# Keyed layer by tiles of 128 tokens, with VectorE multiplying straight from PSUM

### What is the reference?

```python
q = hidden_states @ Wq.T
q = jnp.transpose(q.reshape(b, t, 2, HEADS, RDIM // 2), (2, 0, 1, 3, 4))
sim = jnp.einsum('pbthn,hkpn->pbthk', q, keys)
sx, ix = jax.lax.top_k(sim[0], TOPK)
sy, iy = jax.lax.top_k(sim[1], TOPK)
all_scores = (sx[..., :, None] + sy[..., None, :]).reshape(b, t, HEADS, TOPK * TOPK)
all_indices = (ix[..., :, None] * NUM_KEYS + iy[..., None, :]).reshape(b, t, HEADS, TOPK * TOPK)
scores, pk = jax.lax.top_k(all_scores, TOPK)
indices = jnp.take_along_axis(all_indices, pk, axis=-1)
w = jnp.einsum('btd,bthkd->bthk', hidden_states, down_embed[indices])
w = jax.nn.silu(w) * jax.nn.softmax(scores, axis=-1)
experts_states = jnp.einsum('bthk,bthkd->btd', w, up_embed[indices])
mlp = jax.nn.silu(hidden_states @ Wg.T) * (hidden_states @ Wu.T) @ Wd.T
return mlp + experts_states
```

### Which lines change?

A turn takes 128 tokens instead of 256: all buffers of the picks are halved, and there are 16 turns instead of 8. `acts` gets two buffers, and the copy `g` of the placing products is gone: VectorE multiplies `acts` with `g_ps` in PSUM, 512 columns at a time. TensorE transposes and scores the next tile between the down and the placing products, and no longer after the placing products. VectorE normalises the next tile in the middle of its picks. A down fill is four blocks of 128 columns instead of two of 256. GpSimd forms the one-hot rows of picks 16 to 31 of each tile, VectorE those of 0 to 15.

```diff
-        acts = mem.sbuf("acts", [P, DOWN_BLOCKS, S])
-        g = mem.sbuf("g", [P, EXPERT_BLOCKS, S])
+        acts = mem.sbuf("acts", [P, 2, DOWN_BLOCKS, P])
...
-        d_ps = mem.psum("d_ps", [P, 2, 2, S])
+        d_ps = mem.psum("d_ps", [P, 2, FILL_BLOCKS, P])
...
-        FILLS = DOWN_BLOCKS // 2
-        GATE_FILL = EXPERT_BLOCKS // 2
-        GF = TB * PICKS // BANK_GROUPS
+        FILLS = DOWN_BLOCKS // FILL_BLOCKS
+        GF = PICKS // BANK_GROUPS
...
-            with engine.Fori(1, B // 2 - 1) as i:
+            with engine.Fori(1, NT // 2 - 1) as i:
...
-                    for group in range(PICKS):
-                        last_one = nc.gpsimd.tensor_scalar(out=ones_y[:, j, 1, group, :], in0=iota[:],
-                                                           scalar1=y_t[:, 1, group:group + 1], scalar2=None, op0=ALU.is_equal)
+                    for group in range(FIRST_PICKS, PICKS):
+                        last_one = nc.gpsimd.tensor_scalar(out=ones_y[:, j, group, :], in0=iota[:],
+                                                           scalar1=y_t[:, group:group + 1], scalar2=None, op0=ALU.is_equal)
                     last_one.then_inc(ones_1_ready, 1)
 
             turns(pool, turn)
...
             pe.wait_ge(fold_ready, 1)
             def turn(t, j, ahead, now, before, last_):
                 if last_:
-                    pe.wait_ge(w_ready, (t - 1) * 2)
+                    pe.wait_ge(w_ready, t - 1)
+                    pe.wait_ge(g_read, (t - 1) * GF)
                     need(pe, x_ready, t - 2)
-                    for n in range(TB):
-                        for c in range(UP_BLOCKS):
-                            last = nc.tensor.matmul(y_ps[:, n * D:(n + 1) * D], acts[:, c, n * P:(n + 1) * P], up[:, c, :],
-                                                    start=c == 0, stop=c == UP_BLOCKS - 1)
+                    for c in range(UP_BLOCKS):
+                        last = nc.tensor.matmul(y_ps[:, 0:D], acts[:, j, c, :], up[:, c, :],
+                                                start=c == 0, stop=c == UP_BLOCKS - 1)
                     last.then_inc(y_done, 1)
                 if isinstance(t, int) and t == 1:
                     pe.wait_ge(const_in, 32)
                 if before:
                     for n in range(FILLS):
                         need(pe, d_ready, (t - 1) * FILLS + n - 1)
-                        for c in range(2):
-                            last = nc.tensor.matmul(d_ps[:, n % 2, c, :], down[:, n * 2 + c, :], xn_t[:, 1 - j, :],
+                        for c in range(FILL_BLOCKS):
+                            last = nc.tensor.matmul(d_ps[:, n % 2, c, :], down[:, n * FILL_BLOCKS + c, :], xn_t[:, 1 - j, :],
                                                     start=True, stop=True)
                         last.then_inc(d_done, 1)
+                if ahead:
+                    pe.wait_ge(nb.ready, t + 2)
+                    need(pe, xt_ready, t + 1)
+                    nc.tensor.transpose(xt_ps[:, 0:P], xn[:], ident[:]).then_inc(xt_done, 1)
+                    pe.wait_ge(xt_ready, t + 2)
+                    for p in range(2):
+                        need(pe, sim_ready, (t + 1) * 2 + p - 1)
+                        nc.tensor.matmul(sim_ps[:, p, :], xn_t[:, 1 - j, :], folded[:, p, :],
+                                         start=True, stop=True).then_inc(sim_done, 1)
+                if before:
                     pe.wait_ge(by_token_ready, t)
                     pe.wait_ge(ones_ready, t)
                     pe.wait_ge(ones_1_ready, t)
                     for f in range(GF):
-                        need(pe, g_ready, (t - 1) * GF + f - 1)
+                        need(pe, g_read, (t - 1) * GF + f - 1)
                         for u in range(BANK_GROUPS):
-                            n, group = f // (GF // TB), f % (GF // TB) * BANK_GROUPS + u
-                            last = nc.tensor.matmul(g_ps[:, f % 2, u], ones_y[:, 1 - j, n, group, :],
-                                                    by_token[:, 1 - j, n, group], start=True, stop=True)
+                            group = f * BANK_GROUPS + u
+                            last = nc.tensor.matmul(g_ps[:, f % 2, u], ones_y[:, 1 - j, group, :],
+                                                    by_token[:, 1 - j, group], start=True, stop=True)
                         last.then_inc(g_done, 1)
-                if ahead:
-                    pe.wait_ge(nb.ready, t + 2)
-                    need(pe, xt_ready, t + 1)
-                    for n in range(TB):
-                        last = nc.tensor.transpose(xt_ps[:, n * P:(n + 1) * P], xn[:, n, :], ident[:])
-                    last.then_inc(xt_done, 1)
-                    pe.wait_ge(xt_ready, t + 2)
-                    for n in range(TB):
-                        for p in range(2):
-                            need(pe, sim_ready, (t + 1) * 4 + n * 2 + p - 1)
-                            nc.tensor.matmul(sim_ps[:, p, :], xn_t[:, 1 - j, n * P:(n + 1) * P], folded[:, p, :],
-                                             start=True, stop=True).then_inc(sim_done, 1)
 
             turns(pe, turn)
 
...
 
             def turn(t, j, ahead, now, before, last_):
                 if before:
-                    need(act, y_done, t - 1)
+                    need(act, y_done, t - 2)
                     for n in range(FILLS):
                         act.wait_ge(d_done, (t - 1) * FILLS + n + 1)
-                        nc.scalar.activation(acts[:, n * 2:n * 2 + 2, :], d_ps[:, n % 2],
-                                             ACT.Silu if n < UP_BLOCKS // 2 else ACT.Copy).then_inc(d_ready, 1)
+                        nc.scalar.activation(acts[:, 1 - j, n * FILL_BLOCKS:(n + 1) * FILL_BLOCKS, :], d_ps[:, n % 2],
+                                             ACT.Silu if n < UP_BLOCKS // FILL_BLOCKS else ACT.Copy).then_inc(d_ready, 1)
                 if now:
                     act.wait_ge(gap_ready, t + 1)
                     need(act, spread_ready, t)
                     nc.scalar.activation(ex[:], gap[:], ACT.Exp).then_inc(exp_ready, 1)
-                if before:
-                    need(act, w_ready, (t - 1) * 2)
-                    for f in range(GF):
-                        n, k = f // (GF // TB), f % (GF // TB)
-                        act.wait_ge(g_done, (t - 1) * GF + f + 1)
-                        nc.scalar.activation(
-                            g[:, :, n * P:(n + 1) * P].rearrange("p r (q g) -> p g q r", q=Q4)[:, k * BANK_GROUPS:(k + 1) * BANK_GROUPS],
-                            g_ps[:, f % 2], ACT.Copy).then_inc(g_ready, 1)
                 if ahead:
                     act.wait_ge(xt_done, t + 2)
                     need(act, d_done, t * FILLS)
-                    nc.scalar.activation(xn_t[:, 1 - j, :], xt_ps[:, 0:S], ACT.Copy).then_inc(xt_ready, 1)
+                    nc.scalar.activation(xn_t[:, 1 - j, :], xt_ps[:, 0:P], ACT.Copy).then_inc(xt_ready, 1)
                     need(act, gap_ready, t + 1)
-                    for n in range(TB):
-                        for p in range(2):
-                            act.wait_ge(sim_done, (t + 1) * 4 + n * 2 + p + 1)
-                            nc.scalar.activation(sim[:, p, n], sim_ps[:, p, :].rearrange("p (h k) -> p h k", h=PH),
-                                                 ACT.Copy).then_inc(sim_ready, 1)
+                    for p in range(2):
+                        act.wait_ge(sim_done, (t + 1) * 2 + p + 1)
+                        nc.scalar.activation(sim[:, p], sim_ps[:, p, :].rearrange("p (h k) -> p h k", h=PH),
+                                             ACT.Copy).then_inc(sim_ready, 1)
                 if now:
                     if isinstance(t, int) and t == 0:
                         act.wait_ge(const_set, 1)
                     act.wait_ge(spread_ready, t + 1)
                     need(act, g_done, (t - 1) * GF)
-                    for n in range(TB):
-                        for q in range(Q4):
-                            rows = slice(q * PICKS, (q + 1) * PICKS)
-                            last = nc.scalar.activation(by_token[rows, j, n, :, q, :],
-                                                        spread_t[rows, n].rearrange("p r g -> p g r"), ACT.Copy)
+                    for q in range(Q4):
+                        rows = slice(q * PICKS, (q + 1) * PICKS)
+                        last = nc.scalar.activation(by_token[rows, j, :, q, :],
+                                                    spread_t[rows].rearrange("p r g -> p g r"), ACT.Copy)
                     last.then_inc(by_token_ready, 1)
 
             turns(act, turn)
         @block.vector
...
+            def normalise(t):
+
+                dve.wait_ge(nb.rstd_ready, t * 2 + 4)
+                need(dve, xt_done, t + 1)
+                nc.vector.tensor_scalar(out=xn[:], in0=x[:, bass.ds(t + 1, 1), :],
```

(131 more changed lines are left out.)

### Where does the old version spend its time?

The page is one execution under the profiler, slowest core; times in us unless marked ns, Lnnn a source line. Parts: engine busy times, 40 slices in busy tenths (PEclk is TensorE's granted clock), DMA queues, the critical chain, the costliest instruction groups (busy, mean ns, idle before and its releaser), DMA issues. The chain is left out here.

```text
span 1615.3 us, 26143 instructions
## 1 busy us (share of the span) xinstructions
PE 1103.3 (68%) x7472; PEld 889.6 (55%) x7473; DVE 870.2 (54%) x2643; ACT 619.6 (38%) x1127; POOL 567.4 (35%) x717
## 2 busy tenths in 40 slices
PE   3366419489999519858888726999999877513860
PEld 1255319367777418836566514888878765303650
DVE  2367524377666322257677477777777225431433
ACT  1211103335555302325555516777777523201320
POOL 1011142332221033342322038677776501144226
PEclk9655559699999759969999957999999988756985
DMA  7100011600000001200000020000000012001212
GB/s 237 25 20 17 5 38 55 222 11 11 7 7 1 5 26 41 60 21 11 11 6 4 1 86 1 1 1 0 0 1 1 1 48 80 5 29 46 60 54 72
DMA packets 57991, 53.64 MB, mean 33 GB/s; under 512 B 18321, under 2 KB 53681, under 8 KB 56626
## 3 DMA queue, kind: packets, MB, share of 16 engines
q1 hardware_dynamic: 52370, 29.49, 6.4%
q10 hardware_dynamic: 1440, 14.71, 2.2%
q0 software_dynamic: 4096, 8.40, 1.8%
HBM read 38.83 MB, written 13.63 MB: 32 GB/s over the span
## 5 line engine op out<-in xcount | busy, mean ns | idle before, releaser
L1806 POOL TENSOR_SCALAR pk_ones_y<-pk_iota,pk_y_t 128x128 f32<-128x128 f32 x256 | 228.1, 909 | 94.8 <-DVE pk_y_t L1975 94.8
L1546 ACT ACTIVATE h_p_t<-h_st_ps 128x512 f32<-128x512 f32 x256 | 149.8, 601 | 154.6 <-PE h_st_ps L1360 152.8
L1638 DVE TENSOR_REDUCE h_neg_max<-h_sn_ps 128x2 f32<-128x512 f32 x256 | 171.8, 687 | 51.0 <-PE h_sn_ps L1350 48.5
L1320 POOL CAST h_k_alone<-h_qk 32x512 fp32r<-32x512 f32 x128 | 77.9, 609 | 265.8 <-PE h_st_ps L1360 222.9
L1350 PE MATMUL h_sn_ps<-h_k_alone,h_qk 128*128 128x256 f32 x512 | 140.3, 363 | 20.4 <-DVE h_neg_max L1638 17.5
L1360 PE MATMUL h_st_ps<-h_q_less,h_k_alone 128*128 128x256 f32 x512 | 127.7, 335 | 4.2 <-ACT h_p_t L1546 4.2
L1350 PEld LDWEIGHTS h_sn_ps<-h_k_alone,h_qk 128*128 128x128 f32 x512 | 93.2, 200 | 41.6 <-DVE h_neg_max L1638 25.6
L1846 PEld LDWEIGHTS pk_g_ps<-pk_by_token,pk_ones_y 128*128 128x128 f32 x1024 | 115.6, 192 | 0.4
L1846 PE MATMUL pk_g_ps<-pk_by_token,pk_ones_y 128*128 128x64 f32 x1024 | 115.2, 275 | 0.0
L1836 PE MATMUL pk_d_ps<-pk_xn_t,pk_down 128*128 128x256 f32 x384 | 91.2, 395 | 14.2 <-ACT pk_acts L1874 14.2
L1360 PEld LDWEIGHTS h_st_ps<-h_q_less,h_k_alone 128*128 128x128 f32 x512 | 88.9, 192 | 19.4 <-ACT h_p_t L1546 11.4
(11 more groups left out here) (408 smaller groups left out, 2426.0 us busy)
## 6 DMA issues: line engine op xcount, KB each, us to landing
f_w<-in_f_w ACTq DMA_DIRECT2D x4, 2048.0 KB, 10.0
f_w<-in_f_w ACTq DMA_DIRECT2D x1, 4096.0 KB, 12.2
slots_x<-all_zeros SPq DMA_DIRECT2D x1, 2560.0 KB, 13.1
f3e_xs<-slots_x SPq DMA_DIRECT2D x40, 64.0 KB, 1.8
slots_y<-f3e_ys SPq DMA_DIRECT2D x40, 64.0 KB, 1.6
h_ctx_t<-in_ctx_t SPq DMA_DIRECT2D x16, 128.0 KB, 2.4
f0e_xs<-slots_x SPq DMA_DIRECT2D x24, 64.0 KB, 1.8
slots_y<-f0e_ys SPq DMA_DIRECT2D x24, 64.0 KB, 1.6
```

Of the source, the lines that this page charges most:

```text
L1320: last = nc.gpsimd.tensor_copy(k_alone[rows, j, gp * 2:gp * 2 + 2, hh, :], qk[rows, j, 1, gp * 2:gp * 2 + 2, :])
L1546: nc.scalar.activation(p_t[:, n % 8], st_ps[n % 2][:], ACT.Exp, scale=hw.scale).then_inc(p_ready, 1)
L1638: nc.vector.tensor_reduce(neg_max[:, qt, gp * 2:gp * 2 + 2, hh], sn_ps[k % 2][:], AX.X, ALU.max, negate=True).then_inc(sn_read, 1)
L1806: last_one = nc.gpsimd.tensor_scalar(out=ones_y[:, j, 1, group, :], in0=iota[:], scalar1=y_t[:, 1, group:group + 1], scalar2=None, op0=ALU ...
```

### What were the times without the change?

| | us |
|---|---|
| median of 3 runs | 1615.65 (1615.46 to 1617.54) |
| the profiled execution: its own time | 1617.33 |
| its span | 1615.3 |
| TensorE busy, whole span | 1103.3 (68%) |
| VectorE busy, whole span | 870.2 (54%) |
| ScalarE busy, whole span | 619.6 (38%) |
| GpSimd busy, whole span | 567.4 (35%) |
| stretch 1120 to 1162 us, of 42.0: TensorE, VectorE, ScalarE, GpSimd | 40.12, 33.68, 30.68, 29.98 |

### What was predicted before the run?

TensorE was taken to bound the keyed layer: 46.2 us per 256 tokens against 40.33 costs 41 over 14 turns; shorter filling returns about 18, the last turn about 10; net 13 slower, 1628 us, range 1609 to 1646.

### Faster or slower?

New time over old: 1.0161, so slower.

| | us |
|---|---|
| before, median of 4 runs | 1616.6 (1615.46 to 1619.14) |
| after, median of 4 runs | 1642.62 (1640.2 to 1646.74) |
| ratio after to before, 95% interval | 1.0161 (1.0133 to 1.019) |
| the profiled execution of after: its own time, its span | 1644.85, 1643.1 |

The kernel became 26.0 us slower. In the profiled executions the keyed layer, from the last sum of the layer before it to the end of its last output product, takes 395.7 us before (927.4 to 1323.1) and 422.8 after (925.1 to 1347.9). That is 27.1 of the 27.8 us between the spans.

The account below looks back on a forecast made before the run.

Parts of the forecast that it names:

- TensorE sets the pace of the layer: Keyed layer: TensorE bounds it at 40.33 us per 256 tokens; the removed ScalarE copies and VectorE long multiply were hidden.
- TensorE's own work per token stays: TensorE per 128-token tile: output products 4.6 us, down products 5.5, scores 1.85, placing 7.2.
- The scores wait for ScalarE's table load and exponential: Before the scores: ScalarE copies the transposed tile only after last eviction, table load and exponential, about 2.65 us.
- VectorE's last PSUM read is exposed: Between last placing product and output products: VectorE's read costs 0.69 us, perhaps 1.1 with long stride, plus 0.3 handover.
- the 1.3 of the sum: Term of the 23.1 us turn for the wait between the last placing product and the output products.
- VectorE stays just inside: VectorE, with some 17 us of picking per tile, still fits within TensorE's turn.
- A turn is 23.1 us: Keyed layer, per 128 tokens: 4.6 + 5.5 + 2.65 + 1.85 + 7.2 + 1.3 us.
- all full turns cost this: The 14 full turns, turn 2 to turn 15, were all charged at the 23.1 us turn.
- the forecast had 41: Cost of the 14 full turns: 7 x 5.9 = 41 us, from 46.2 against 40.33 us per 256 tokens.
- The shorter filling gives back 18 us and the last turn 10: Layer's ends: less TensorE idling and earlier down products save about 18 us; a last turn half as long, about 10.
- The other side: Strongest case for faster: ScalarE's chain and VectorE's last read mostly hidden, period 21.6 us, kernel 1606 us; faster chance 0.22.

### Why the direction was right and the size was half

Forecast were 13 us slower (1628 from 1615.65); measured were 26.0 slower, at a ratio of 1.0161 (1.0133 to 1.019). The main cause of the measured outcome is that tiles of 128 tokens and the new order leave two of TensorE's waits exposed in every full turn, 2.36 us before the scores and 1.2 before the output products, and that these waits also pull its clock down for a spell in about every second turn. The clock is worth 12 us of the 26: with unused products laid into both waits, so that only the idle time and not the order changed, the kernel took 1630.47 us instead of 1642.62. The other 14 are, in that kernel's trace and to within half a microsecond, 39.2 us of longer turns and 14.0 more behind them, less 39.6 of shorter filling. Of the 5.5 us that 256 tokens take longer in fast turns (two of 22.93 against 40.33), 5.2 are TensorE's waits: twice 3.55 us, against 1.89 in a turn before.

- *TensorE sets the pace of the layer; the copies and VectorE's long multiply that the change removes were hidden.* Right. ScalarE lost 42 us of work and nothing came of it. Taking 8 of the 16 one-hot rows a tile off VectorE left the time at 1641.21 us.
- *TensorE's own work per token stays.* Right: output products 4.73 us, down products 5.64, scores 1.98, placing 7.25, against forecasts of 4.6, 5.5, 1.85 and 7.2.
- *The scores wait for ScalarE's table load and exponential, about 2.65 us from the last down product.* Right: the transpose starts at 1135.33 and the scores at 1137.96, 2.63 later.
- *VectorE's last PSUM read is exposed, 0.69 us or 1.1 with the long stride, and 0.3 of handover.* Right at the upper figure: 1.114 us a read, and TensorE idles 1.18 to 1.26 us against the 1.3 of the sum. The Trainium skill, "SBUF — State Buffer", section "Door 1: The DMA port swizzle", says that consecutive accesses inside one 16-byte line run at full bandwidth and each crossing to another line pays; the trace agrees in kind, with 1.114 us for elements 512 bytes apart and 0.688 for contiguous ones, though no run changed the distance alone.
- *VectorE stays just inside.* Right, and narrowly. With ScalarE's exponential moved behind its copy of the transposed tile, TensorE's wait before the scores fell from 2.36 to 0.82 us, but its placing products then waited for VectorE's first read: 0.5 to 0.7 us in the 8 of 10 turns where VectorE stood waiting for the moved exponential (0.9 to 1.2 us), and 1.13 in the two where it ran through.
- *A turn is 23.1 us.* Right for a turn at 2.4 GHz: 22.93 us. **The failed step is the next one, that all full turns cost this.** The sum had no term for the clock. The 13 full turns average 23.93, since in 7 of them the scores or the output products run at 1.2 GHz for a spell: scores of 3.5 to 3.7 us instead of 1.98, or output products of 6.1 instead of 4.73. The 14 turns from 980.90 to 1318.74 take 337.8 us; the 7 turns of twice the tokens before the change, 1023.01 to 1311.21, take 288.2. That is 49.6 more, and the forecast had 41. With both waits filled the 14 turns take 327.4 (983.06 to 1310.42), 39.2 more. The forecast's 41 was thus right for a clock that holds.
- *The shorter filling gives back 18 us and the last turn 10.* The total of 28 was 5 too much, and that it came so near is luck, as each part missed by more. Up to the first output product 39.8 come back and not 18 (55.8 us instead of 95.6). The second scores and the first down products came early, as forecast, but inside those down products the wait for ScalarE's eviction stayed: 8.15 us, against 9.45 before. And behind the 14 turns nothing comes back, 17.2 are lost. There one more turn of 22.8 us, for which the sum had no term, and output products of 6.33 stand against the 11.9 us of before's last output products alone. Of this, 3.2 us are the clock again (25.9 us instead of 29.1 with the waits filled).
- *The other side: both waits mostly hidden, a turn of 21.6 and 1606 us.* Not in this kernel. With the output products moved behind the down products, which covers both, and 8 one-hot rows a tile moved from VectorE to GpSimd, it took 1624.24 us: a wait came back in the placing products, up to 1.8 us for VectorE, with slow spells behind it.

The trace of before gave a hint. There TensorE waited 12.7 us between 1000 and 1250 us and the granted clock was 0.99, with one slow spell in five turns: behind a wait of 1.2 us, as it stands in every turn, the scores took 5.45 us instead of 3.79. And behind waits of 5.6 us the last two groups of output products took 11.47 and 11.92 us instead of 9.20. The forecast about tripled the waits and kept the clock. The Trainium skill, "TensorE: Matmul & The Clock Gate", section "A second HAM failure mode: psum-queue depth-cycling", tells of a kernel in which, with HAM as its name for the clock gate, "the PE micro-idles between MM groups frequently enough that HAM oscillates". The trace of the changed kernel agrees: no wait in its 13 full turns is over 2.4 us, and the clock still moves between its two levels.

What stays open is what decides how much clock a kernel loses. It isn't the idle time alone: with the exponential moved behind the copy, TensorE idled less in a turn (about 2.6 us instead of 3.6) but the granted clock was 0.88 instead of 0.96 and the kernel took 1657.43 us. Also not tried were the old order within tiles of 128, and tiles of 256 with VectorE's direct read, so the shares of the tile size and of the order aren't separated.

### What carries over to other kernels?

Halving the tile of this pipelined loop left TensorE's work per token as it was, but every wait that stands once per turn then stands twice for the same tokens; count the exposed waits of the bounding engine per turn, and set them against the filling that the smaller tile saves (here 39.8 us saved, 66.8 lost from the first output product on). Give TensorE's waits a second price, the clock: read the granted clock of a stretch beside its idle time, and where a change adds waits to every turn, put a spell at 1.2 GHz in part of the turns into the range: here waits of 2.4 and 1.2 us in turns of 23 us brought one in 7 of 13 turns, and waits of 1.2, 0.4 and 0.3 in turns of 40 us one in 5. Before taking a wait off one engine, look at how far behind the next engine's chain is, here under 1 us, and at who waits for the instruction that is moved back, here VectorE for the exponential; both repairs tried turned one wait into another.

### What did the runs show of the hardware that was not expected?

- Waits of 1.2 us alone, once per turn of about 23 us with the other at 0.58, brought a spell at 1.2 GHz in 7 of 13 turns (output products of 6.36 us instead of 4.73); with the waits at 0.57 and 0.3 the granted clock was 1.00 over 250 us. The kernel became 12.2 us faster by computing more.
- With ScalarE's exponential moved behind its copy TensorE idled less in sum, and the clock was worse, 0.88 against 0.96, and the kernel 15 us slower.
- VectorE's in-place multiply of 512 columns from PSUM took 1.114 us where its SBUF elements lay 512 bytes apart and 0.688 where they were contiguous. ScalarE's table load took 1.28 us, and the exponential began 1.29 after the load's start (1159.08 to 1160.37).
